# Grams in eight pieces with other work between them, and the odd tile transposed among the lookups

## The chip, the cores and the metric

One core of one Trainium2 chip runs the kernel. The metric is the device time of one execution in microseconds. The kernel before takes 503.4 us, the median of 3 runs (502.38 to 504.44).

## The reference

It is the top of a recommendation model. For each of 2048 samples, 26 ids pick one row of 128 numbers from each of 26 tables; with the sample's 128 dense features that makes 27 vectors. All 351 dot products of different vectors, the dense features, and the dense features once more go through three layers.

```
e = stack([tbl_0[ids[:, 0]], ..., tbl_25[ids[:, 25]]], axis=1)
combined = concatenate([dense[:, None, :], e], axis=1)          # 2048 x 27 x 128
dots = einsum('bfd,bgd->bfg', combined, combined)[:, triu_i, triu_j]
h = concatenate([dense, dots, dense], axis=1)                   # 607 wide
h = maximum(h @ W_top1 + b_top1, 0)                             # 512
h = maximum(h @ W_top2 + b_top2, 0)                             # 256
y = h @ W_top3                                                  # 1
```

## The kernel before, in words

The samples are 16 tiles of 128, taken in 8 pairs of an even and an odd tile. Everything is kept transposed: `feats` holds, for both tiles of a pair, the 128 dimensions on partitions and 27 columns for each sample. Columns come by three ways.

The 16 larger tables are *gathered*: GpSimd issues one indirect DMA (a gather, L318) for each table and tile, 128 rows into one of three slots of `emb`. A `flip(t, k)` (L330) then transposes group k of four gathered tables on TensorE (L336) into a bank of `flip_ps`, and ScalarE copies it to `feats` (`keep`, L500). The 10 smaller tables are *looked up* without a DMA: VectorE compares the ids with row numbers (`mark`, L536) and TensorE multiplies the tables, split in two parts `hi` and `lo`, with these marks (`look_up`, L354): 172 matmuls a pair in five groups of two tables, which ScalarE copies too (L578). Marks are a ring of 28 chunks, so VectorE can be 28 chunks ahead. The dense column is copied by ScalarE.

A `gram(t, part)` (L362) forms the dot products of a tile: for each sample one small product of its 27 columns with themselves, in single precision two matmuls with a weight load each, 512 instructions a tile, in four quarters of 64 matmuls. VectorE lays the result out (`lay_out`, L505: two transposes L514 and a copy L522), `pair_rows` (L380) transposes it on TensorE into `xT`, and the layers follow for a whole pair: four chunks of the first layer (q 0 to 3, `layer`, L391), two of the second (q 4, 5) and the third, with ScalarE's activations between (L605).

TensorE's order is written out by hand (L443 to L494) and shifts work between pairs: pair i first does its lookups; then the layers of pair i - 1 are woven with the grams of pair i. In the even gram each quarter is followed by one flip of the odd tile (`weave`), and chunks of the first layer stand around them. In the odd gram each quarter is followed by a flip of the next pair's even tile, with the second layer between, and the third after it. For the first three pairs (`EARLY`) the even tile is flipped among the lookups instead. The banks of `flip_ps`, three in all, are used in the order of the list `turns` (L187), which follows TensorE's order; the user of a bank waits until ScalarE has copied what the third before it left. ScalarE has the copies in the same order (L627 to L674).

GpSimd is paced. `places_of` (L211) lists TensorE's steps of a pair with hand-given lengths (1.0 for half a looked-up table, 1.9 for a layer chunk, 0.8 for a gram quarter, 0.7 for a flip), and `pace` (L234) lets a gather wait for the step that lies `PACE_LEAD` = 0.7 of a pair ahead of its even share of the pair. SyncE loads the ids of the next lookups when the marks of this pair are made, and stores the output.

Of the kernel before, what the change touches and what calls it, by code (L numbers as in the profile page):

```python
# [4 lines left out]
P = 128  # L5
# [3 lines left out]
QUAD = 32  # L9
# [11 lines left out]
EARLY = 3  # L21
PACE_LEAD = 0.7
# [26 lines left out]
def tower(nc, dense_columns, ids_by_sample, ids_in_pairs, row_numbers, tables, small_rows, eye, w1_pairs, w1, b1,  # L49
# [32 lines left out]
    assert H1C == 4 and H2C == 2 and GROUPS == 4  # L82

    ctx = ExitStack()
    with ctx:
# [75 lines left out]
        s_gram = sem("gram_quarters")  # L161
# [26 lines left out]
        for i in range(pairs):  # L188
            early = LOOK_FIRST
            turns += [("look", i, k) for k in range(early)]  # L190
            turns += [("flip", 2 * i, k) for k in range(GROUPS)] if i < EARLY else []
            turns += [("look", i, k) for k in range(early, LOOK_GROUPS)]
            turns += [("flip", 2 * i + 1, k) for k in range(GROUPS)]
            turns += [("flip", 2 * i + 2, k) for k in range(GROUPS)] if EARLY <= i + 1 < pairs else []
# [16 lines left out]
        def places_of(i):  # L211


            places = [(s_looked, HALVES * i + h + 1, 1.0) for h in range(HALVES)]
            layers = [[(s_mm, STEPS * (i - 1) + q + 1, 1.9)] if i else [] for q in range(STEPS)]

            def woven(t, part, with_flip):
                flips = [(s_flip, GROUPS * (t + 1) + part + 1, 0.7)] if with_flip else []
                return [(s_gram, 4 * t + part + 1, 0.8)] + flips

            places += layers[0] + woven(2 * i, 0, True) + layers[1] + woven(2 * i, 1, True) + woven(2 * i, 2, True)
            places += layers[2] + woven(2 * i, 3, True) + layers[3] + layers[4]
            for part in range(4):
                places += woven(2 * i + 1, part, EARLY <= i + 1 < pairs) + (layers[5] if part == 1 else [])
            return places + layers[6]
# [98 lines left out]
        def _(pe):  # L324
# [37 lines left out]
            def gram(t, part):  # L362
# [10 lines left out]
                for n in range(QUAD // 4 * part, QUAD // 4 * (part + 1)):  # L373
# [17 lines left out]
            def layer(i, q):  # L391

                bank = mlp_ps[:, q % 2, 0:2 * P]
                if q != 1 and (i or q):

                    pe.wait_ge(s_act, STEPS * i + max(q - 1, 0))
                if q < H1C:
                    for c in range(CHUNKS):
                        nc.tensor.matmul(bank, w1p_sb[0:CHUNK, c, q * P:(q + 1) * P],  # L399
                                         xT[0:CHUNK, c, :, :], start=(c == 0), stop=False)  # L400
                    last = nc.tensor.matmul(bank, w1d_sb[:, q * P:(q + 1) * P],  # L401
                                            dense_sb[:, i % DENSE_PAIRS, :], start=False, stop=True)
                else:
                    for c in range(H1C):
# [5 lines left out]
                last.then_inc(s_mm, 1)  # L410

            def first_layer(i, chunks=range(H1C)):
                for q in chunks:
                    if q == 0:

                        pe.wait_ge(s_xT, 2 * i + 2)
                    layer(i, q)

            def second_layer(i, chunks=range(H2C)):
                for q in chunks:  # L420
                    layer(i, H1C + q)

            def third_layer(i):
                for c in range(H2C):
# [4 lines left out]
                last.then_inc(s_mm, 1)  # L429
# [7 lines left out]
            def weave(t, parts):  # L437

                for part in parts:
                    gram(t, part)  # L440
                    flip(t + 1, part)
# [3 lines left out]
            for i in range(pairs):  # L445
# [7 lines left out]
                if i == 0:  # L453
                    weave(0, range(4))
                    for part in range(4):
# [15 lines left out]
                if i < last:  # L471
                    second_layer(i - 1, range(0, 1))
                    for part in range(4):
# [10 lines left out]
            gram(tiles - 1, 0)  # L484
            gram(tiles - 1, 1)
            pair_rows(tiles - 2)
            gram(tiles - 1, 2)
            gram(tiles - 1, 3)
            second_layer(last - 1)
            pair_rows(tiles - 1)  # L490
            third_layer(last - 1)
            first_layer(last)
            second_layer(last)
# [10 lines left out]
        def _(dve):  # L504
            def lay_out(t):  # L505
# [3 lines left out]
                dve.wait_ge(s_gram, 4 * (t + 1))  # L509
# [223 lines left out]
```

## Time and profile before

| | |
|---|---|
| median of 3 runs | 503.4 us |
| profiled execution | 505.97 us |
| its span, first to last instruction | 504.1 us |
| instructions | 13947 |
| TensorE matmul busy | 400.2 us (79%) |
| GpSimd busy | 276.5 us (55%) |
| VectorE busy | 253.4 us (50%) |
| ScalarE busy | 138.4 us (27%) |
| mean granted TensorE clock | 0.905 |

A busy share is over the whole span. PE is TensorE's matmuls and PEld its weight loads, which overlap them; DVE is VectorE, ACT ScalarE, POOL GpSimd. Matmuls are pipelined and their ends are modelled, so the distance between starts tells more than a row's duration. The granted clock is 1.0 at 2.4 GHz and 0.5 at 1.2 GHz. "issue" as a releaser is idle time that ended without any wait that the profile shows. In the views of time, us count from the span's start.

### The profile page before, as it was taken

Reading aid. Unit: us, or ns where it says so; the run is one execution under the profiler, and the core shown is the slowest. Engines: PE = TensorE matmul, PEld = TensorE weight load, DVE = VectorE, ACT = ScalarE, POOL = GpSimd, SP = SyncE. Lnnn points to the kernel's source line nnn. Section 1 sums busy time; section 2 is a strip of 40 time slices with the busy share of each in tenths; the row PEclk is TensorE's granted clock in tenths of the full one; section 3 lists DMA queues with packets and bytes.
Section 4 is the critical chain, followed back from the end, with each engine's and each line's share of the span. In section 5 each row is a group of like instructions: output and inputs, shape, how many; then the busy total and the mean of one; then the engine's idle time right before and its main releaser. Section 6 shows DMA issues by size and latency. Waiting matters only on the chain.

```text
span 504.1 us, 13947 instructions
## 1 busy us (share of the span) xinstructions
PE 400.2 (79%) x6192; PEld 344.1 (68%) x6192; DVE 253.4 (50%) x748; ACT 138.4 (27%) x195; POOL 276.5 (55%) x260
## 2 busy tenths in 40 slices
PE   1616766993678888799878988799778988799988
PEld 1516755993467886698666976599566966589866
DVE  4927831880056822678064931678055841669110
ACT  3305311240121523231322322241223323232412
POOL 6765654697357555565556655656456655657000
PEclk9956775798698999899898998999799999989989
DMA  8931431012111121122211131112211131111000
GB/s 276 364 110 33 136 90 39 13 35 92 27 39 34 44 90 37 35 63 61 69 38 39 40 94 34 39 53 78 55 43 29 43 100 34 35 43 27 3 3 1
DMA packets 13677, 31.72 MB, mean 63 GB/s; under 512 B 5301, under 2 KB 6205, under 8 KB 13618
## 3 DMA queue, kind: packets, MB, share of 16 engines
q0 software_dynamic: 8192, 16.79, 12.3%
q1 hardware_dynamic: 5426, 14.04, 7.8%
q8 instruction: 49, 0.80, 0.7%
q14 instruction: 10, 0.08, 0.1%
HBM read 30.81 MB, written 0.01 MB: 61 GB/s over the span
## 4 chain that ended last, share of the span: by engine, by line
PE 72%; issue 13%; another core or an unknown queue 5%; DVE 3%; ACT 3%; DMA 2%; SPq 1%; ACTq 0%
PE flip_ps L354 29%; PE gram_ps L376 14%; PE mlp_ps L399 9%; PE flip_ps L336 8%; PE mlp_ps L408 6%; DVE marks L536 3%; PE mlp_ps L401 3%; DMA w_sb<-small_rows 2%; PE mlp_ps L427 2%; PE pairs_ps L387 1%; ACT feats L578 1%; ACT hi L630 1%; SPq L249 1%; ACT feats L500 0%
## 5 line engine op out<-in xcount | busy, mean ns | idle before, releaser
L318 POOL DMA_INDIRECT emb<-tbl,idx x256 | 276.3, 1079 | 188.4 <-issue 58.9
L536 DVE TENSOR_SCALAR marks<-id_cols,row_no 125x256 fp32r<-125x256 int16 x688 | 202.9, 370 | 34.2 <-remote 17.9
L354 PE MATMUL flip_ps<-marks,hi 125*128 125x256 f32 x688 | 175.8, 294 | 25.5 <-issue 22.6
L354 PE MATMUL flip_ps<-marks,lo 125*128 125x256 f32 x688 | 172.3, 289 | 7.4 <-issue 7.3
L354 PEld LDWEIGHTS flip_ps<-marks,hi 125*128 125x128 f32 x688 | 135.9, 198 | 32.1 <-issue 23.5
L354 PEld LDWEIGHTS flip_ps<-marks,lo 125*128 125x128 f32 x688 | 136.0, 198 | 9.1 <-issue 9.0
L376 PE MATMUL gram_ps<-feats 128*27 128x27 f32 x4096 | 74.3, 199 | 64.3 <-issue 62.9
L514 DVE STREAM_TRANSPOSE dots<-gram_ps 128x864 f32<-128x864 f32 (+1 forms) x32 | 25.3, 829 | 190.3 <-PE gram_ps L376 190.3
L376 PEld LDWEIGHTS gram_ps<-feats 128*27 128x27 f32 x4096 | 56.6, 111 | 92.2 <-issue 89.2
L578 ACT COPY feats<-flip_ps 128x512 f32<-128x512 f32 x40 | 46.8, 1170 | 156.2 <-PE flip_ps L354 92.9
L500 ACT COPY feats<-flip_ps 128x512 f32<-128x512 f32 x64 | 45.2, 717 | 109.1 <-PE flip_ps L336 103.4
L399 PE MATMUL mlp_ps<-xT,w1p_sb 117*128 117x256 f32 x192 | 51.5, 408 | 0.5 <-ACT y_sb L613 0.5
L336 PE MATMUL flip_ps<-ident,emb 128*128 128x128 f32 x256 | 45.6, 308 | 4.2 <-ACT feats L578 3.8
L605 ACT ACTIVATE hT<-mlp_ps,b_sb 128x256 f32<-128x256 f32 x48 | 22.8, 474 | 69.3 <-PE mlp_ps L401 33.6
L399 PEld LDWEIGHTS mlp_ps<-xT,w1p_sb 117*128 117x128 f32 x192 | 37.2, 206 | 5.5 <-ACT xT L598 1.0
L336 PEld LDWEIGHTS flip_ps<-ident,emb 128*128 128x128 f32 x256 | 30.0, 152 | 7.5 <-ACT feats L578 4.5
L408 PE MATMUL mlp_ps<-hT,w_sb 128*128 128x256 f32 x128 | 33.5, 411 | 0.0
L408 PEld LDWEIGHTS mlp_ps<-hT,w_sb 128*128 128x128 f32 x128 | 26.3, 211 | 4.0
L401 PE MATMUL mlp_ps<-dense_sb,w1d_sb 128*128 128x256 f32 x64 | 20.3, 400 | 0.0
L401 PEld LDWEIGHTS mlp_ps<-dense_sb,w1d_sb 128*128 128x128 f32 x64 | 13.1, 205 | 2.1
L522 DVE COPY pair_dots<-dots 128x351 f32<-128x351 f32 x16 | 12.4, 772 | 0.6
L598 ACT COPY xT<-pairs_ps 117x384 f32<-117x384 f32 x16 | 8.3, 522 | 11.8 <-PE pairs_ps L387 11.8
(23 smaller groups left out, 64.4 us busy)
## 6 DMA issues: line engine op xcount, KB each, us to landing
id_cols<-ids_in_pairs SPq DMA_DIRECT2D x7, 640.0 KB
emb<-tbl,idx POOLq DMA_INDIRECT x256
feats<-small_rows SPq DMA_DIRECT2D x5, 512.0 KB, 5.5
dense_sb<-dense_columns SPq DMA_DIRECT2D x4, 256.0 KB
w1p_sb<-w_pairs SPq DMA_DIRECT2D x1, 702.0 KB
hT<-small_rows SPq DMA_DIRECT2D x1, 640.0 KB
w1p_sb<-small_rows SPq DMA_DIRECT2D x1, 640.0 KB
dots<-small_rows SPq DMA_DIRECT2D x1, 640.0 KB
```

The lines of the kernel that those rows point to most:

```text
L318: nc.gpsimd.indirect_dma_start(emb[:, v, (f - 1) * P:f * P], None, tables[order[f - 1]][:, :], bass.IndirectOffsetOnAxis(ap=idx[:, t, orde ...
L336: last = nc.tensor.transpose(flip_ps[:, m % FLIP_BANKS, (f - 1) % GROUP, :], emb[:, v, (f - 1) * P:f * P], ident[:, :])
L354: last = nc.tensor.matmul(flip_ps[:, m % FLIP_BANKS, 2 * (s % 2):2 * (s % 2) + 2, :], part[s][0:R[s], half * x + c, :], marks[0:R[s], MARK ...
L376: last = nc.tensor.matmul(gram_ps[QUAD * j:QUAD * j + F, n, 0:F], row, row, start=True, stop=True)
L399: nc.tensor.matmul(bank, w1p_sb[0:CHUNK, c, q * P:(q + 1) * P], xT[0:CHUNK, c, :, :], start=(c == 0), stop=False)
L401: last = nc.tensor.matmul(bank, w1d_sb[:, q * P:(q + 1) * P], dense_sb[:, i % DENSE_PAIRS, :], start=False, stop=True)
L408: last = nc.tensor.matmul(bank, w2_sb[:, c, (q - H1C) * P:(q - H1C + 1) * P], h1T[:, c, :], start=(c == 0), stop=(c == H1C - 1))
L500: copy(feats[:, u, :, 1 + GROUP * k:1 + GROUP * k + n], flip_ps[:, m % FLIP_BANKS, 0:n, :].rearrange("d f p -> d p f")).then_inc(s_kept[u], 1)
L514: nc.vector.transpose(dots[:, g0 * QUAD:(g0 + n) * QUAD].rearrange("p (g f) -> p g f", f=QUAD), gram_ps[:, :, 0:n].rearrange("p n g -> p g ...
L536: last = nc.vector.tensor_scalar(marks[0:R[s], MARKS_AT[h] + c, :], id_cols[0:R[s], s, :], row_no[0:R[s], s, half * x + c:half * x + c + 1 ...
L578: nc.scalar.copy(feats[:, :, :, f:f + n].rearrange("d u p f -> d f u p"), flip_ps[:, m % FLIP_BANKS, 0:2 * n, :].rearrange("d (f u) p -> d ...
L605: nc.scalar.activation(h[:, c, :], mlp_ps[:, q % 2, 0:2 * P], ACT.Relu, bias=b[:, c:c + 1]).then_inc(s_act, 1)
```

## The change

The gram of a tile is cut into eight pieces of 32 matmuls. Between them stand parts of the layers, which `layer` and `third_layer` can now do chunk by chunk, so that after each piece comes other work. From the fourth pair on (i >= 3) the odd tile's group k - 1 is flipped after lookup group k of its own pair, not within the even gram. ScalarE's copies, the order of the banks and the places for the pacing follow, with other lengths: 1.15 for half a looked-up table, 0.4 for a piece, and a lead of 0.75. In the first pair the even gram keeps its flip after every two pieces; the last odd gram is eight pieces in a row with the paired rows after the fourth, as before. The core of the diff:

```diff
-PACE_LEAD = 0.7
+PACE_LEAD = 0.75
+PIECES = 8
...
         for i in range(pairs):
             early = LOOK_FIRST
-            turns += [("look", i, k) for k in range(early)]
+            if i >= EARLY:
+                for k in range(LOOK_GROUPS):
+                    turns += [("look", i, k)] + ([("flip", 2 * i + 1, k - 1)] if k else [])
+            else:
+                turns += [("look", i, k) for k in range(early)]
...
+            def looks(h):
+                return s_looked, HALVES * i + h + 1, 1.15
+            def piece(t, part):
+                return s_gram, PIECES * t + part + 1, 0.4
...
-                for n in range(QUAD // 4 * part, QUAD // 4 * (part + 1)):
+                for n in range(QUAD // PIECES * part, QUAD // PIECES * (part + 1)):
...
-            def layer(i, q):
+            def layer(i, q, parts=range(4)):
...
             def looking_up(i, groups=range(LOOK_GROUPS)):
                 for k in groups:
                     look_up(i, k)
                     if i and k == 1:
                         pair_rows(2 * i - 1)
+                    if i >= EARLY and k:
+                        flip(2 * i + 1, k - 1)
...
+            def even_gram(i):
+                def odd_flip(k):
+                    if i < EARLY:
+                        flip(2 * i + 1, k)
+                layer(i - 1, 0)
+                gram(2 * i, 0)
+                odd_flip(0)
+                layer(i - 1, 1, range(0, 1))
+                gram(2 * i, 1)
+                layer(i - 1, 1, range(1, 3))
+                gram(2 * i, 2)
+                odd_flip(1)
+                layer(i - 1, 1, range(3, 4))
+                gram(2 * i, 3)
+                layer(i - 1, 2, range(0, 2))
+                gram(2 * i, 4)
+                odd_flip(2)
+                layer(i - 1, 2, range(2, 3))
+                gram(2 * i, 5)
+                layer(i - 1, 2, range(3, 4))
+                layer(i - 1, 3, range(0, 1))
+                gram(2 * i, 6)
+                odd_flip(3)
+                layer(i - 1, 3, range(1, 2))
+                gram(2 * i, 7)
+                layer(i - 1, 3, range(2, 4))
+            def odd_gram(i):
+                def next_flip(k):
+                    if i + 1 >= EARLY:
+                        flip(2 * i + 2, k)
+                layer(i - 1, 4, range(0, 2))
+                gram(2 * i + 1, 0)
+                next_flip(0)
+                layer(i - 1, 4, range(2, 3))
+                gram(2 * i + 1, 1)
+                pair_rows(2 * i)
+                layer(i - 1, 4, range(3, 4))
+                gram(2 * i + 1, 2)
+                next_flip(1)
+                layer(i - 1, 5, range(0, 1))
+                gram(2 * i + 1, 3)
+                layer(i - 1, 5, range(1, 3))
+                gram(2 * i + 1, 4)
+                next_flip(2)
+                layer(i - 1, 5, range(3, 4))
+                gram(2 * i + 1, 5)
+                third_layer(i - 1, range(0, 1))
+                gram(2 * i + 1, 6)
+                next_flip(3)
+                gram(2 * i + 1, 7)
+                third_layer(i - 1, range(1, 2))
...
-                first_layer(i - 1, range(0, 1))
-                weave(2 * i, range(0, 1))
-                first_layer(i - 1, range(1, 2))
-                weave(2 * i, range(1, 3))
-                first_layer(i - 1, range(2, 3))
-                weave(2 * i, range(3, 4))
-                first_layer(i - 1, range(3, H1C))
+                even_gram(i)
                 if i < last:
-                    second_layer(i - 1, range(0, 1))
-                    for part in range(4):
-                        gram(2 * i + 1, part)
-                        if i + 1 >= EARLY:
-                            flip(2 * i + 2, part)
-                        if part == 0:
-                            pair_rows(2 * i)
-                        if part == 1:
-                            second_layer(i - 1, range(1, 2))
-                    third_layer(i - 1)
+                    odd_gram(i)
```

## Rows read from the trace of the kernel before

**Rows 1.** The page: its chain by engine, and the group of gathers.

```profile
PE 72%; issue 13%; another core or an unknown queue 5%; DVE 3%; ACT 3%; DMA 2%; SPq 1%; ACTq 0%
...
L318 POOL DMA_INDIRECT emb<-tbl,idx x256 | 276.3, 1079 | 188.4 <-issue 58.9
```

**Rows 2.** The waits of TensorE over the whole span.

```profile
PE gram_ps L376 <- issue: 62.9, 103, 6.0
```

**Rows 3.** Windows: lookups (216.2, 388.1, 445.6) and phases, busy us and counts by engine, clock, DMA.

```profile
183.90:216.20 32.30, 26.10 (x601) 20.33 (x599) 11.71 (x33) 9.99 (x16) 17.16 (x18) 0.95 0.13 35
216.20:239.10 22.90, 22.45 (x177) 21.29 (x177) 18.65 (x60) 6.00 (x7) 14.05 (x15) 1.00 0.22 62
239.10:274.40 35.30, 28.20 (x601) 21.06 (x599) 12.59 (x34) 10.01 (x16) 19.70 (x19) 0.91 0.18 50
...
296.10:330.10 34.00, 26.66 (x600) 20.19 (x600) 11.78 (x33) 10.03 (x17) 18.68 (x18) 0.95 0.18 52
...
352.30:388.10 35.80, 27.28 (x600) 20.87 (x600) 11.78 (x33) 9.99 (x17) 19.45 (x19) 0.90 0.17 47
388.10:410.60 22.50, 22.09 (x176) 21.20 (x177) 18.22 (x60) 5.96 (x7) 14.12 (x15) 1.00 0.19 53
410.60:445.60 35.00, 27.14 (x600) 20.15 (x599) 11.81 (x33) 10.01 (x17) 19.49 (x19) 0.95 0.18 50
445.60:466.60 21.00, 21.00 (x176) 20.94 (x177) 17.65 (x60) 5.96 (x8) 14.31 (x10) 1.00 0.13 35
466.60:483.40 16.80, 15.15 (x564) 12.55 (x562) 2.34 (x3) 6.33 (x10) 0.00 (x0) 0.99 0.01 3
```

**Rows 4.** Timeline of TensorE in the last pair: start, us, what.

```profile
466.40 1.46 PE L399 MATMUL mlp_ps<-xT,w1p_sb 117*128 117x256 f32 x6
...
468.22 0.74 PE L376 MATMUL gram_ps<-feats 128*27 128x27 f32 x64
468.89 0.66 PE L336 MATMUL flip_ps<-ident,emb 128*128 128x128 f32 x4
...
478.44 1.30 PE L376 MATMUL gram_ps<-feats 128*27 128x27 f32 x128
479.66 0.59 PE L387 MATMUL pairs_ps<-ident,pair_dots 128*117 128x128 f32 x3
```

**Rows 5.** Timeline of TensorE in the phase of pair 5, odd gram.

```profile
381.92 0.59 PE L376 MATMUL gram_ps<-feats 128*27 128x27 f32 x46
382.82 0.27 PE L376 MATMUL gram_ps<-feats 128*27 128x27 f32 x6 [0.31 <-issue]
383.58 0.26 PE L376 MATMUL gram_ps<-feats 128*27 128x27 f32 x5 [0.49 <-issue]
...
385.20 0.66 PE L336 MATMUL flip_ps<-ident,emb 128*128 128x128 f32 x4
385.78 0.74 PE L376 MATMUL gram_ps<-feats 128*27 128x27 f32 x64
...
387.04 1.02 PE L427 MATMUL mlp_ps<-hT,w_sb 128*1 128x256 f32 x4
```

**Rows 6.** Timeline of GpSimd in the same phase; a row is one gather.

```profile
371.72 0.95 POOL L318 DMA_INDIRECT emb<-tbl,idx  x1 [1.73 <-PE flip_ps L336]
...
375.68 0.94 POOL L318 DMA_INDIRECT emb<-tbl,idx  x1 [0.52 <-issue]
378.70 3.32 POOL L318 DMA_INDIRECT emb<-tbl,idx  x1 [2.08 <-PE flip_ps L336]
382.32 0.95 POOL L318 DMA_INDIRECT emb<-tbl,idx  x1 [0.30 <-issue]
383.57 0.95 POOL L318 DMA_INDIRECT emb<-tbl,idx  x1 [0.30 <-issue]
386.62 0.95 POOL L318 DMA_INDIRECT emb<-tbl,idx  x1 [2.11 <-PE flip_ps L336]
```

**Rows 7.** The page: VectorE's two transposes of a tile.

```profile
L514 DVE STREAM_TRANSPOSE dots<-gram_ps 128x864 f32<-128x864 f32 (+1 forms) x32 | 25.3, 829 | 190.3 <-PE gram_ps L376 190.3
```

More of the change, by code:

```diff
@@ L211, in places_of, with part_of_layers, flips @@
         def places_of(i):
[L214 to L222, printed above, removed]
-            for part in range(4):
-                places += woven(2 * i + 1, part, EARLY <= i + 1 < pairs) + (layers[5] if part == 1 else [])
-            return places + layers[6]
+            def looks(h):
+                return s_looked, HALVES * i + h + 1, 1.15
+            def part_of_layers(q):
+                return [(s_mm, STEPS * (i - 1) + q + 1, 1.9)] if i else []
+            def piece(t, part):
+                return s_gram, PIECES * t + part + 1, 0.4
+            def flips(t, k):
+                return [(s_flip, GROUPS * t + k + 1, 0.7)] if t % 2 or EARLY <= t // 2 < pairs else []
+            even, odd, following = 2 * i, 2 * i + 1, 2 * i + 2
+            places, behind = [], [flips(odd, k) if i < EARLY else [] for k in range(GROUPS)]
+            for h in range(HALVES):
+                places += [looks(h)] + (flips(odd, h // 4 - 1) if i >= EARLY and h > 4 and h % 4 == 3 else [])
+            places += part_of_layers(0) + [piece(even, 0)] + behind[0] + [piece(even, 1), piece(even, 2)] + behind[1]
+            places += part_of_layers(1) + [piece(even, 3), piece(even, 4)] + behind[2] + [piece(even, 5)]
+            places += part_of_layers(2) + [piece(even, 6)] + behind[3] + [piece(even, 7)] + part_of_layers(3)
+            places += [piece(odd, 0)] + flips(following, 0) + [piece(odd, 1)] + part_of_layers(4)
+            places += [piece(odd, 2)] + flips(following, 1) + [piece(odd, 3), piece(odd, 4)] + flips(following, 2)
+            places += part_of_layers(5) + [piece(odd, 5), piece(odd, 6)] + flips(following, 3)
+            return places + [piece(odd, 7)] + part_of_layers(6)
         reached = []
@@ L389, in pair_rows @@
                 last.then_inc(s_pairs, 1)
-            def layer(i, q):
+            def layer(i, q, parts=range(4)):
                 bank = mlp_ps[:, q % 2, 0:2 * P]
-                if q != 1 and (i or q):
+                if q == 0 and 0 in parts:
+                    pe.wait_ge(s_xT, 2 * i + 2)
+                if q != 1 and (i or q) and 0 in parts:
                     pe.wait_ge(s_act, STEPS * i + max(q - 1, 0))
[L397 to L404, printed above, removed]
+                for c in parts:
+                    if q < H1C and c < CHUNKS:
+                        last = nc.tensor.matmul(bank, w1p_sb[0:CHUNK, c, q * P:(q + 1) * P],
+                                                xT[0:CHUNK, c, :, :], start=(c == 0), stop=False)
+                    elif q < H1C:
+                        last = nc.tensor.matmul(bank, w1d_sb[:, q * P:(q + 1) * P],
+                                                dense_sb[:, i % DENSE_PAIRS, :], start=False, stop=True)
+                    else:
                         if q == H1C:
@@ L409, in layer, with third_layer @@
                                                 h1T[:, c, :], start=(c == 0), stop=(c == H1C - 1))
[L410 to L424, printed above, removed]
+                if 3 in parts:
+                    last.then_inc(s_mm, 1)
+            def third_layer(i, parts=range(H2C)):
+                for c in parts:
                     pe.wait_ge(s_act, STEPS * i + H1C + c + 1)
@@ L428, in third_layer @@
                                             start=(c == 0), stop=(c == H2C - 1))
-                last.then_inc(s_mm, 1)
+                if H2C - 1 in parts:
+                    last.then_inc(s_mm, 1)
             def looking_up(i, groups=range(LOOK_GROUPS)):
@@ L435, in looking_up, with grams @@
                         pair_rows(2 * i - 1)
[L437 to L441, printed above, removed]
+                    if i >= EARLY and k:
+                        flip(2 * i + 1, k - 1)
+            def grams(t, part):
+                gram(t, part)
+                flip(t + 1, part // 2)
+                gram(t, part + 1)
+            def even_gram(i):
[49 more added lines that the diff above has]
+                third_layer(i - 1, range(1, 2))
             pe.wait_ge(s_zeroed, 1)
@@ L453, in _ @@
                 if i == 0:
-                    weave(0, range(4))
-                    for part in range(4):
+                    for part in range(0, PIECES, 2):
+                        grams(0, part)
+                    for part in range(PIECES):
                         gram(1, part)
@@ L505, in lay_out @@
             def lay_out(t):
-                dve.wait_ge(s_gram, 4 * (t + 1))
+                dve.wait_ge(s_gram, PIECES * (t + 1))
                 if t:
@@ L621, in keep_lookups @@
                         keep_pairs(2 * i - 1)
+                    if i >= EARLY and k:
+                        keep(2 * i + 1, k - 1)
             def keep_all(t, groups=range(GROUPS)):
```

42 lines of the change are left out of this document (22 added, 20 removed).

## The prediction

> **What bounds the kernel now.** I began with the chain that ended last: 72% of it is TensorE and 13% is "issue", time in which nothing that the profile shows is waited for [rows 1]. So TensorE sets the end, and the question is why it idles. The waits of TensorE answer in one line: 62.9 us in 103 waits stand ahead of the gram matmuls (L376), all put down to "issue" [rows 2]. Cut by stage [rows 3], a pair has two halves: the lookups (21 to 23 us) and the rest of the pair, which I call the phase: four chunks of the first layer, two of the second, the third, two grams and eight transposed groups. The five phases of pairs 2 to 6 take 32.3, 35.3, 34.0, 35.8 and 35.0 us.
>
> What a phase would take without idling is read where it runs freely. In the last pair [rows 4] a layer chunk takes 1.82 us to the next gram (466.40 to 468.22), a gram quarter 0.67 us to the next operation (468.22 to 468.89), and a double quarter 1.22 us (478.44 to 479.66). So 64 gram matmuls cost 0.55 us and each change to a gram and back some 0.12 us. A flip takes 0.58 us (385.20 to 385.78) [rows 5], the third layer 1.0 us [rows 5], and rows paired 0.5 us [rows 4]. A free phase is 6 x 1.82 + 8 x 0.67 + 8 x 0.58 + 1.0 + 0.5 = 22.4 us. The five phases are 60.4 us over that, the four of pairs 3 to 6 12.6 us each.
>
> Where it goes is seen in one quarter [rows 5]: from 381.92 46 matmuls run through, then 6, 5 and more come at starts 0.75 us apart. Each matmul has a weight load, so 46 are 92 instructions that were ready, and after that about 12 instructions arrive per 0.76 us (382.82 to 383.58), 16 per us. Yet at 385.78 all 64 go through at once. GpSimd's rows beside it [rows 6] show the difference: a gather starts at 382.32, where the gap begins, another at 383.57, and none between 384.5 and 386.62. From 371.72 to 375.68 there are four in a row. In the last pair, whose gathers are all done, GpSimd has no instruction in 466.6 to 483.4 [rows 3], and neither the quarter at 468.22 nor the double one at 478.44 shows a gap [rows 4]. I read this as: from shortly after a gather's start until some 1.3 us later TensorE gets its instructions at 16 per us; otherwise as fast as it uses them. This link is inferred from times that coincide; no row names a releaser.
>
> The Trainium skill, Runtime: NRT & Kernel Launch, section Instruction fetch mechanics, speaks against it: instruction fetch is hidden there, since the sequencer dispatches more slowly than its memory fills. By that rule the gaps would belong to dispatch itself and cutting grams smaller would save nothing. The trace disagrees in part: 64 matmuls with their loads passed in 0.55 us in the last pair [rows 4].
>
> **The change, part by part.** *Grams in eight pieces.* A piece has 32 matmuls, 64 instructions: fewer than the 92 that stood ready, of which I take 85 for an average. The gaps shown begin after the 46th matmul, so a piece itself fits. Behind it comes 0.4 to 1.3 us of layers or flips, which use few instructions (a chunk 16 in 1.82 us, a flip 8 in 0.58 us). With the odd flips gone a free phase is 20.1 us, plus eight more changes at 0.12 = 1.0, so 21.1 us with 1,170 instructions or so: 57 per us. One gather slows the supply for 1.3 us, in which 74 are wanted and 85 + 21 are there: no gap. With n gathers in a row, 1.25 us apart (382.32 to 383.57) [rows 6], the queue runs dry after 85 / (57 - 16) = 2.07 us, and of what is left of 1.25 n + 0.05 us, 41 / 57 = 0.72 is lost: 0.35 us for two, 1.25 for three, 2.15 for four. The seven gathers of rows 6 from 371.72 to 383.57 stand as four, one, two: 2.5 us, 0.36 us each.
>
> *Pacing.* GpSimd waits for signals from TensorE at places that the kernel weighs by hand. The new weights give the lookups with their flips 25.8 of 48.3 units (before 20 of 45.3), so of 32 gathers 15 instead of 18 fall in the phase; the rows show 18 and 19 [rows 3]. 15 x 0.36 = 5.4 us of gaps stay, and I leave 1.0 us for the lower clock and single waits (the granted clock of these phases is 0.90 to 0.95 [rows 3]). So the excess falls from 12.6 to 6.4 us: 4 x 6.2 = **-24.8 us** for pairs 3 to 6. Pair 2 keeps its odd flips in the phase; of its 9.9 us I take **-4.5**; for pair 1, whose phase also waits for weights, **-3.5**. Bounds for all of this: nothing saved, and all but 1 us of each excess, 4 x 11.6 + 8.9 + 8 = -63. The value sits in the middle because both kinds of quarter stand in the rows, gapped and clear.
>
> *More changes between kinds of matmul*: 8 x 0.12 = 1.0 us a pair for pairs 1 to 6 and half in pair 7: **+6.3**. It is on the path; bounds 0 (hidden in gaps that remain) and +7.
>
> *Odd flips among the lookups, pairs 3 to 7.* Four flips, 2.3 us, leave the phase (counted above in the free phase: 22.4 to 20.1) and enter the lookups. Pure lookups take 21.0 us in pair 7 but 22.9 and 22.5 in pairs 3 and 6 [rows 3], since TensorE there catches up with VectorE's marks. Flips give VectorE 2.3 us more, which hides that wait. As the free phase already gave the 2.3 us back, the lookups must take them as a cost: 5 x 2.3 = 11.6; the phase's fall by 2.3 in pairs 3 to 6 and in 7 is the same 11.6, so the move is zero but for the hidden wait: 1.9 and 1.5 us over pair 7 in these two, of which I take 1 a pair for the four: **-4**. Bounds: -7, and +3 if a flip waits. What it could wait for: its gathers, due a quarter pair (some 14 us) before the lookups start for group 0, which is flipped a fifth of a pair into them; and its bank, which ScalarE empties in 1.2 us while a lookup group takes over 4. Behind a waiting flip stand the next lookups on TensorE, and behind those VectorE, whose marks reuse their buffer. I see no such wait at this lead; SyncE's loads hang on the same marks and run earlier, not later.
>
> *VectorE.* The last odd piece now ends nearer to the next lookups. Laying out begins with two transposes of 0.829 us in the mean [rows 7], with 28 chunks of marks already made, so nothing. The odd gram waits for the even one's two transposes, 1.66 us, covered by half a layer 3 and half a layer 4, 1.8 us: nothing, save in the last pair, where half a layer 3 (0.9 us) is all: **+0.9**.
>
> Sum: -24.8 - 4.5 - 3.5 + 6.3 - 4 + 0.9 = **-29.6 us**, made on an execution of 505.97 us (span 504.1). That stands 2.6 us above the median 503.4, no stage of it being special, so I set the difference against the median: **474 us**.
>
> **The rivals.** (a) *The gaps go altogether.* If any other work refills the queue, as the flip before 385.78 seems to [rows 5], only 1 us a phase stays: -63 + 6.3 - 4 + 0.9, about 443, and with a tail of waits 448. For it: no gap shown starts before the 46th matmul. Against: the four gathers in a row. 0.17.
> (b) *Gathers crowd.* 32 gathers at 1.08 us [rows 1] plus 0.30 idle [rows 6] are 44 us of a pair forecast at 51: nearly continuous. With 20 in the phase at 0.5 us each, the excess is 11, and pairs 3 to 6 save 1.6 each: -6.4 - 2 - 1 - 4 + 7.2, about 497. 0.13.
> (c) *Slower: the supply, not the burst, is the bound.* The place is the gap between two pieces: of 85 instructions a piece leaves 21, the quarter chunk and the next piece want 68, and if the missing 47 do not arrive within the 0.85 us of piece and quarter chunk, the second piece waits as the second half of the quarter did. It decides from a supply below 55 per us there, and the 16 per us in gathers is below it. Then no gap goes, only moves, and the changes (+6.3), the last wait (+0.9) and flips that find VectorE no later come on top: about 510. Against: a layer's own instructions are few, so its time is free refill. 0.08; this is what the skill's rule would give.
> (d) *Nothing*: half a gain eaten by the changes, within 0.5%. 0.05.
>
> **The numbers.** The forecast itself has 0.57. Faster by over 0.5% holds it, (a) and (b): 0.87; same 0.05; slower 0.08. (0.5% is about what a measurement of this kernel can tell from no change.) The range takes in (a) and most of (b): 448 to 497.
>
> **What would show it.** Right: the waits for "issue" ahead of gram matmuls fall from 62.9 to about 30 us; phases of pairs 3 to 6 near 27.5 us and lookups near 23.4; few gaps in single gathers, those left where three or four gathers follow each other. Wrong: gaps now before the 20th matmul of a piece (c), 20 or more gathers in the phase (b), or TensorE waiting ahead of a flip in the lookups for a gather or for ScalarE.

## The result and the profile after

The changed kernel takes 490.27 us, the median of 10 runs (485.68 to 496.9), beside 503.42 us for the kernel before in the same rounds: a ratio of 0.9723 [0.9686, 0.9761]. This ratio and all below compare the fast runs of both kernels, without executions that lie over 1.5% above a kernel's fastest; the medians take in all. The profiled execution took 490.42 us with a span of 488.5, 15.6 us less than that of before. So it is faster by 2.8%, where 5.9% was forecast.

The page of the kernel after, its chain by engine and its group of gathers (as in [rows 1]):

```profile
PE 79%; issue 15%; DVE 4%; another core or an unknown queue 1%; ACT 1%
...
L334 POOL DMA_INDIRECT emb<-tbl,idx x256 | 261.1, 1020 | 180.3 <-PE gram_ps L392 55.3
```

The waits of TensorE in the kernel after (as in [rows 2]): total us, times, longest.

```profile
PE flip_ps L370 <- issue: 41.8, 36, 11.0
PE gram_ps L392 <- issue: 27.9, 48, 4.0
```

The wait that the change aims at fell from 62.9 to 27.9 us. But the one ahead of the lookups is now 41.8 us in 36 waits; it was 29.8 in 14. Of these, 33.3 us stand ahead of pair 1 (28.6 before), and 8.5 us in the lookups of pairs 3 to 6; before, those of all pairs from pair 1 on had 1.2 us. These are the windows of the kernel after by stage, lookups and phase in turn, from pair 1; the columns are those of [rows 3].

```profile
91.30:119.70 28.40, 25.68 (x193) 25.39 (x192) 21.93 (x73) 8.46 (x11) 15.80 (x17) 0.88 0.20 60
119.70:148.10 28.40, 24.09 (x585) 16.68 (x583) 9.93 (x31) 7.06 (x12) 17.54 (x15) 1.00 0.14 37
...
202.30:233.80 31.50, 27.60 (x191) 25.91 (x191) 20.15 (x61) 7.54 (x11) 20.39 (x22) 0.84 0.22 59
233.80:264.20 30.40, 26.01 (x586) 18.09 (x584) 10.34 (x32) 7.26 (x13) 14.89 (x16) 0.94 0.19 54
264.20:289.40 25.20, 23.61 (x193) 22.84 (x193) 19.70 (x61) 7.84 (x11) 16.18 (x17) 1.00 0.24 69
289.40:317.10 27.70, 23.81 (x584) 16.29 (x582) 9.70 (x31) 7.58 (x13) 18.05 (x14) 0.99 0.13 34
317.10:345.50 28.40, 26.58 (x190) 25.30 (x191) 20.04 (x61) 7.73 (x10) 17.58 (x19) 0.89 0.25 70
345.50:374.70 29.20, 25.95 (x587) 17.76 (x585) 10.39 (x32) 7.33 (x13) 14.39 (x16) 0.94 0.16 46
374.70:399.90 25.20, 23.51 (x193) 22.79 (x193) 19.77 (x61) 7.72 (x11) 16.16 (x17) 1.00 0.23 69
399.90:429.40 29.50, 25.74 (x585) 17.62 (x583) 10.38 (x32) 7.45 (x13) 14.40 (x16) 0.94 0.15 38
```

The x of a window counts a gather on its border too, so a number of gathers in the text can differ by one from it. Read by halves, the phases of pairs 3 to 6 fell from 35.0 us in the mean to 29.2. But the lookups of these pairs, 31.5, 25.2, 28.4 and 25.2 us, were 22.3 in the mean before and hold only 2.3 us of moved flips. From the start of pair 3 to that of pair 7 it is 227.1 us (429.4 - 202.3) where it was 229.4 (445.6 - 216.2): the part that the change is about gained 2.3 us. Most of the 15.6 us came from pair 1, which went from 68.6 to 56.8 us. Before, pair 1 looked like this in the windows:

```profile
90.60:115.40 24.80, 24.47 (x193) 23.94 (x193) 20.45 (x73) 8.36 (x11) 19.15 (x8) 0.93 0.13 44
115.40:159.20 43.80, 27.67 (x584) 20.71 (x583) 10.75 (x32) 7.25 (x12) 24.71 (x24) 0.81 0.14 37
```

In its lookups GpSimd is busy for 19.15 us with eight gathers only, and then 24 fall in the phase. The timeline of GpSimd before shows one of the eight (start, us, idle time before):

```profile
94.83 13.97 POOL L318 DMA_INDIRECT emb<-tbl,idx  x1 [3.82 <-PE flip_ps L354]
109.11 0.95 POOL L318 DMA_INDIRECT emb<-tbl,idx  x1 [0.30 <-issue]
```

and that of VectorE before, what goes on beside it:

```profile
93.72 14.27 DVE L536 TENSOR_SCALAR marks<-id_cols,row_no 125x256 fp32r<-125x256 int16 x54
```

A gather of 13.97 us ends 0.81 us after an unbroken run of 54 marks has ended (107.99); I call such a gather held. The kernel after has the same thing, smaller, ahead of the lookups of pair 3. GpSimd's timeline:

```profile
195.94 6.00 POOL L334 DMA_INDIRECT emb<-tbl,idx  x1 [2.13 <-issue]
202.24 0.94 POOL L334 DMA_INDIRECT emb<-tbl,idx  x1 [0.30 <-issue]
203.49 0.95 POOL L334 DMA_INDIRECT emb<-tbl,idx  x1 [0.30 <-issue]
...
213.63 0.94 POOL L334 DMA_INDIRECT emb<-tbl,idx  x1 [0.30 <-issue]
...
253.08 1.01 POOL L334 DMA_INDIRECT emb<-tbl,idx  x1 [1.08 <-PE flip_ps L352]
254.76 1.03 POOL L334 DMA_INDIRECT emb<-tbl,idx  x1 [0.68 <-PE gram_ps L392]
256.50 1.01 POOL L334 DMA_INDIRECT emb<-tbl,idx  x1 [0.71 <-PE gram_ps L392]
```

VectorE's timeline of the same kernel, two runs of marks:

```profile
193.67 7.44 DVE L592 TENSOR_SCALAR marks<-id_cols,row_no 125x256 fp32r<-125x256 int16 x28
...
251.87 7.85 DVE L592 TENSOR_SCALAR marks<-id_cols,row_no 125x256 fp32r<-125x256 int16 x28
```

The gather of 195.94 ends at 201.94, again 0.83 us after the run of 28 marks (201.11). The gathers that its wait has held back then follow 1.25 us apart, ten in a row, and TensorE's timeline in these lookups becomes thin:

```profile
207.49 0.28 PE L370 MATMUL flip_ps<-marks,lo 125*128 125x256 f32 x1
...
208.74 0.28 PE L370 MATMUL flip_ps<-marks,lo 125*128 125x256 f32 x1
209.45 0.38 PE L370 MATMUL flip_ps<-marks,hi 125*128 125x256 f32 x1 [0.43 <-DVE marks L592]
...
210.89 0.58 PE L370 MATMUL flip_ps<-marks,lo 125*128 125x256 f32 x1 [0.44 <-issue]
211.27 0.41 PE L370 MATMUL flip_ps<-marks,hi 125*128 125x256 f32 x1
211.48 0.41 PE L370 MATMUL flip_ps<-marks,lo 125*128 125x256 f32 x1
...
214.44 0.56 PE L370 MATMUL flip_ps<-marks,hi 125*128 125x256 f32 x1 [1.05 <-issue]
```

Until 207.49 these matmuls start 0.12 us apart; after it a few come every 0.7 us. So lookups starve as grams do, once gathers stand in a long row. The waits are not all of it: from 211.27 on even neighbours start 0.21 us apart. The granted clock of these lookups is 0.84 and of those of pair 5 0.89, where pairs 4 and 6 have 1.00. By 0.84 some 10 of the 31.5 us ran at 1.2 GHz (an estimate, 2 x 0.16 x 31.5); the lower clock came after TensorE had begun to idle between matmuls.

Most gathers that begin beside marks are not held. In the kernel after, 3 were held, and 76 others that began within a run of twelve or more marks took 1.12 us at most; in the kernel before it was 8, and 67 that took 1.07 at most. The held ones of both end 0.12 or 0.81 to 0.83 us after a run. Beside the second run above three gathers passed (253.08, 254.76, 256.50), and there the 28 marks took 7.85 us where they took 7.44 beside the held gather, 0.14 us more for each that passed. What decides whether a gather is held, the rows do not show.

The Trainium skill, SBUF — State Buffer, section Who interferes with whom, has GpSimd and VectorE's two-port modes, which tensor_scalar can enter, share a port pair as a lock, so that GpSimd can't write the descriptors of its DMAs, and another kind of DMA (HWDGE) is to be used instead. That one of the two engines waits for the other agrees with the held gathers (they end 0.81 and 0.83 us after the marks) and with the longer run beside those that passed; the hold lasts for the whole run, 28 or 54 instructions. Whether these marks run in such a mode no run here shows.

### The profile page after: what moved, and what is told of

It is laid out like the page before. It is cut to its first block, busy times and chain, and to the rows that moved or that the text cites. A ratio compares the mean times of both kernels' runs of the same rounds, so it can differ in the third digit from the quotient of the medians.

```text
span 488.5 us, 13947 instructions
## 1 busy us (share of the span) xinstructions
PE 402.1 (82%) x6192; PEld 335.9 (69%) x6192; DVE 253.5 (52%) x748; ACT 134.1 (27%) x195; POOL 261.3 (53%) x260
## 4 chain that ended last, share of the span: by engine, by line
PE 79%; issue 15%; DVE 4%; another core or an unknown queue 1%; ACT 1%
PE flip_ps L370 35%; PE gram_ps L392 13%; PE mlp_ps L418 10%; PE flip_ps L352 7%; PE mlp_ps L427 6%; PE mlp_ps L421 3%; DVE marks L592 3%; PE pairs_ps L403 1%; PE mlp_ps L436 1%; DVE lo L600 1%; ACT feats L634 0%; DVE dots L570 0%; ACT feats L556 0%; DVE gram_ps L603 0%
## 5 line engine op out<-in xcount | busy, mean ns | idle before, releaser
L334 POOL DMA_INDIRECT emb<-tbl,idx x256 | 261.1, 1020 | 180.3 <-PE gram_ps L392 55.3
L592 DVE TENSOR_SCALAR marks<-id_cols,row_no 125x256 fp32r<-125x256 int16 x688 | 203.3, 371 | 43.7 <-remote 28.4
L370 PE MATMUL flip_ps<-marks,hi 125*128 125x256 f32 x688 | 181.6, 300 | 30.3 <-issue 27.6
L370 PE MATMUL flip_ps<-marks,lo 125*128 125x256 f32 x688 | 178.0, 295 | 14.6 <-issue 14.2
L370 PEld LDWEIGHTS flip_ps<-marks,hi 125*128 125x128 f32 x688 | 139.7, 203 | 38.2 <-issue 34.6
L370 PEld LDWEIGHTS flip_ps<-marks,lo 125*128 125x128 f32 x688 | 139.8, 203 | 16.8 <-issue 16.8
L392 PEld LDWEIGHTS gram_ps<-feats 128*27 128x27 f32 x4096 | 53.9, 109 | 74.1 <-issue 72.5
L392 PE MATMUL gram_ps<-feats 128*27 128x27 f32 x4096 | 72.2, 197 | 32.3 <-issue 27.9
L418 PE MATMUL mlp_ps<-xT,w1p_sb 117*128 117x256 f32 x192 | 57.6, 414 | 0.5 <-ACT y_sb L669 0.5
L352 PE MATMUL flip_ps<-ident,emb 128*128 128x128 f32 x256 | 42.9, 293 | 5.9 <-ACT feats L634 3.0
L418 PEld LDWEIGHTS mlp_ps<-xT,w1p_sb 117*128 117x128 f32 x192 | 33.8, 197 | 5.9 <-ACT xT L654 1.0
L427 PEld LDWEIGHTS mlp_ps<-hT,w_sb 128*128 128x128 f32 x128 | 21.8, 190 | 2.1
```

What stands on the lines that cost most here:

```text
L334: nc.gpsimd.indirect_dma_start(emb[:, v, (f - 1) * P:f * P], None, tables[order[f - 1]][:, :], bass.IndirectOffsetOnAxis(ap=idx[:, t, orde ...
L352: last = nc.tensor.transpose(flip_ps[:, m % FLIP_BANKS, (f - 1) % GROUP, :], emb[:, v, (f - 1) * P:f * P], ident[:, :])
L370: last = nc.tensor.matmul(flip_ps[:, m % FLIP_BANKS, 2 * (s % 2):2 * (s % 2) + 2, :], part[s][0:R[s], half * x + c, :], marks[0:R[s], MARK ...
L392: last = nc.tensor.matmul(gram_ps[QUAD * j:QUAD * j + F, n, 0:F], row, row, start=True, stop=True)
L418: last = nc.tensor.matmul(bank, w1p_sb[0:CHUNK, c, q * P:(q + 1) * P], xT[0:CHUNK, c, :, :], start=(c == 0), stop=False)
L427: last = nc.tensor.matmul(bank, w2_sb[:, c, (q - H1C) * P:(q - H1C + 1) * P], h1T[:, c, :], start=(c == 0), stop=(c == H1C - 1))
```

## The experiments

Ratios are against the kernel before in the same rounds, with 95% intervals. The kernel before took 503.42 us in the rounds of the change, 505.79 in those of the first four runs below, 495.9 in those of the next four and 494.65 in those of the last four, the last three sets on three chips. So times of different rounds are compared by ratio and not in us, and windows of different rounds with that reserve.

**One part of the change at a time.** First the eight pieces alone, with the odd flips in the even gram and the pacing of before:

```diff
+MOVED = 99
-PACE_LEAD = 0.75
+PACE_LEAD = 0.7
-                return s_looked, HALVES * i + h + 1, 1.15
+                return s_looked, HALVES * i + h + 1, 1.0
-            if i >= EARLY:
+            if i >= MOVED:
```

(the last edit at each place where an odd flip moves).

> Eight pieces and the parts of layers between them, but the odd tile stays transposed in the even gram for every pair, and the pacing is that of before (1.0 for half a looked-up table, lead 0.7). Theory A (gathers that follow each other starve TensorE wherever they fall, and the new pacing moved them from the phase into the lookups): lookups of pairs 2 to 6 return to those of before (21.7 to 24.7 us), phases of pairs 3 to 6 near 32 us, total about 480 us. Theory B (the transposes among the lookups make the lookups long): the same lookups, but phases only the 2.3 us of the flips above those of the changed kernel, 31.5 us, about 478 us; so this run alone does not part A from B. Theory C (the supply of instructions is conserved: cutting moves gaps and saves none): 490 us or more.

Measured: 1.0056 [0.9948, 1.0164], 514.26 us. The windows of pair 4's phase, and GpSimd's timeline ahead of it:

```profile
283.70:324.20 40.50, 29.91 (x601) 20.59 (x599) 9.83 (x31) 9.69 (x16) 24.19 (x23) 0.79 0.19 54
```
```profile
270.65 11.81 POOL L335 DMA_INDIRECT emb<-tbl,idx  x1 [1.29 <-PE flip_ps L371]
```

A gather held for 11.81 us ahead of a phase of 40.5 us with 22 gathers, at a granted clock of 0.79; the other phases of pairs 1 to 6 take 27.0 to 33.8. The lookups of these pairs, with 23.4 to 27.1 us, are longer than before here too, though no flip has moved into them: it isn't the flips that make them long. The ratio lies far from the 480 us of theory A, which knew nothing of held gathers: six of them, of 4.3 to 11.8 us, stand between the start of pair 2's phase and the lookups of pair 7.

Then the flips alone, on the kernel before, with its quarters and its pacing:

```diff
+            if i >= EARLY:
+                for k in range(LOOK_GROUPS):
+                    turns += [("look", i, k)] + ([("flip", 2 * i + 1, k - 1)] if k else [])
...
+                    if i >= EARLY and k:
+                        flip(2 * i + 1, k - 1)
```

> The kernel before with the odd tile transposed among the lookups from the fourth pair on, grams in quarters, pacing lengths of before. A: lookups of pairs 3 to 6 grow by the 2.3 us of the flips and little more (24 to 25 us), phases fall by 2.3 to 4 us, total 499 to 504 us. B: lookups of pairs 3 to 6 at 26 us or more, total 505 to 515 us. C: as A.

Measured: 1.0052 [0.9993, 1.0110], 508.02 us. Lookups of pairs 3 to 6 take 23.2 to 24.4 us, phases 33.7 to 35.2. The flips cost the lookups 1.7 us in the mean and free 0.9 in the phase; waits ahead of a flip are 1.9 us in the lookups of all four pairs.

Then the pacing, in two ways. In the kernel after with lighter lookups, which by the weights alone gives them fewer gathers:

```diff
-                return s_looked, HALVES * i + h + 1, 1.15
+                return s_looked, HALVES * i + h + 1, 0.8
```

> The changed kernel with one number undone: half a looked-up table weighs 0.8 in the pacing, not 1.15, which puts 14 to 15 gathers of a pair in the lookups as before and 17 to 18 in the phase. A: lookups of pairs 1 to 6 fall by 2 to 4 us each, phases grow by 1 to 2, total 480 to 486 us. B: lookups of pairs 3 to 6 stay at 25 to 31 us and phases grow, total 490 to 496 us. C: 488 to 492 us, gaps only change place.

Measured: 1.0243 [1.0171, 1.0316], 517.95 us. Windows of pair 5:

```profile
330.10:361.70 31.60, 27.28 (x193) 25.87 (x193) 19.81 (x61) 8.15 (x12) 19.95 (x21) 0.84 0.26 74
361.70:388.50 26.80, 23.39 (x585) 16.07 (x584) 9.71 (x31) 7.27 (x13) 16.12 (x12) 1.00 0.12 30
```

Phases of 26.6 to 28.1 us in pairs 3 to 6 are near the forecast, and the lookups take it back: 30.5 to 31.8. The windows of pairs 3 to 6 have 20 or 21 gathers in the lookups and 11 or 12 in the phase, the reverse of the 14 to 15 and 17 to 18 that were expected: what is held ahead of the lookups comes in them. Ahead of each stands a held gather, here of pair 6 in GpSimd's timeline and the marks beside it in VectorE's:

```profile
381.54 6.55 POOL L334 DMA_INDIRECT emb<-tbl,idx  x1 [1.58 <-PE flip_ps L352]
```
```profile
379.83 7.44 DVE L592 TENSOR_SCALAR marks<-id_cols,row_no 125x256 fp32r<-125x256 int16 x28
```

And the kernel before with the change's pacing:

```diff
-PACE_LEAD = 0.7
+PACE_LEAD = 0.75
-            places = [(s_looked, HALVES * i + h + 1, 1.0) for h in range(HALVES)]
+            places = [(s_looked, HALVES * i + h + 1, 1.15) for h in range(HALVES)]
```

> The kernel before with the two numbers of the new pacing alone (1.15 for half a looked-up table, lead 0.75). A: lookups of pairs 1 to 6 grow by 2 to 4 us each, gaps ahead of the gram matmuls fall from 62.9 to 45 to 55 us, total 500 to 510 us. B: lookups as before (21.7 to 24.7 us), total 498 to 503 us. C: total within 1% of before, gaps in the grams fewer and in the lookups more.

Measured: 1.0258 [1.0167, 1.0349], 520.39 us. Without the pieces the pacing is a loss, more than was expected.

**Breaking the run of marks.** Held gathers had now appeared ahead of the longest stages. To test that the run holds them, VectorE waits after each looked-up table (some nine of a pair's 86 marks) until its own last mark is done; nothing else is changed. On the kernel after and on the one before:

```diff
                 last.then_inc(s_marked, 1)
+                if x:
+                    dve.wait_ge(s_marked, g + 1)
```

> The changed kernel with one wait more: after every second half of a looked-up table VectorE waits for its own marks, so that no run of marks is unbroken for more than some 10 chunks (2.6 us). Theory D (a gather that meets an unbroken run of marks is held until the run ends, up to 14 us; the gathers held up then follow each other at 1.25 us, and TensorE starves where that falls): no gather over 3.5 us from pair 1 on, at most 18 gathers in the lookups of a pair, lookups of pairs 3 and 5 (31.6 and 28.4 us) at 26 us or less, total 476 to 485 us. Theory C (supply conserved, holding of gathers irrelevant): same time or a few us slower, 490 to 498 us. Theory B (the flips among the lookups are the cost): lookups of pairs 3 to 6 unchanged.

> The same wait in the kernel before. D: the gather of 14.0 us in pair 1's lookups is gone, pair 1's phase (43.9 us, 24 gathers) falls to 33 to 36 us, total 490 to 497 us; this would show how much of the change's gain is not of its pieces. C: pair 1's phase stays at 40 us or more, total 503 to 510 us.

Measured: after 0.9613 [0.9564, 0.9661], 476.63 us; before 0.9788 [0.9724, 0.9851], 484.51 us. In neither does a gather take over 2.2 us, nor in the four runs with these waits below; in all eight kernels without them some are held, and each of these ends 0.12 to 0.83 us after a run of marks. Windows of pair 1 and pair 5, first of the kernel after with these waits:

```profile
91.60:117.20 25.60, 24.41 (x193) 23.86 (x193) 22.60 (x73) 8.36 (x11) 15.40 (x16) 0.94 0.21 60
117.20:144.20 27.00, 24.24 (x585) 16.97 (x583) 10.71 (x32) 7.03 (x12) 14.40 (x15) 1.00 0.18 47
...
309.30:333.60 24.30, 23.07 (x192) 22.60 (x192) 19.67 (x61) 7.91 (x11) 15.46 (x17) 1.00 0.29 71
333.60:362.20 28.60, 25.00 (x586) 17.01 (x584) 11.21 (x32) 7.44 (x13) 15.14 (x17) 0.98 0.18 48
```

then of the kernel before with them (pair 1's phase, and pair 5):

```profile
113.70:145.00 31.30, 25.61 (x586) 19.46 (x584) 10.96 (x32) 7.27 (x12) 15.47 (x17) 0.89 0.17 47
...
312.40:335.10 22.70, 22.23 (x177) 21.21 (x177) 18.80 (x60) 5.99 (x7) 14.33 (x15) 1.00 0.24 60
335.10:367.40 32.30, 25.39 (x602) 19.37 (x600) 11.94 (x33) 9.79 (x16) 16.39 (x19) 1.00 0.19 54
```

Added waits that save 2.1% of the kernel before (484.51 us beside 495.9) show that its runs of marks cost it that much; that they do so by the held gathers is argued from where the time falls. Pair 1's phase takes 31.3 us beside 43.8; those of pairs 3 to 6 take 32.2 beside 35.0, of which the other rounds may be a part. In the kernel after the lookups of pairs 3 and 5, behind held gathers, fall to 24.6 and 24.3 us, and those of pairs 4 and 6 stay within 0.6 of 25.2. With the held gathers gone on both sides the change is worth 0.9788 - 0.9613 = 1.8% of the time before.

**Without gathers.** From the seventh tile on SyncE loads 128 neighbouring rows of each table in the place of the gather, under the same waits, so those tiles hold other rows than the ids name:

```diff
-            for t in range(tiles):
+            for t in range(PLAIN_FROM):
...
+                    sp.dma_start(emb[:, t % SLOTS, (f - 1) * P:f * P],
+                                 tables[order[f - 1]][P * (t % 7):P * (t % 7) + P, :]).then_inc(s_row[t % SLOTS][k], 16)
```

> The changed kernel, where from the seventh tile on each gather is replaced by a plain load of 128 neighbouring rows of the same table, the same bytes into the same place under the same waits, issued by SyncE; the rows loaded are not those that the ids name. If what starves TensorE is the making of a gather on GpSimd: no gaps over 0.3 us within gram pieces after some 175 us, pairs 3 to 6 at 44 to 47 us each, span 440 to 455 us. If it is the data that arrives: gaps as with gathers, span 480 to 495 us.

> The same replacement in the kernel before. If the making of a gather starves TensorE: pairs 3 to 6 at 43 to 46 us each, gaps ahead of the gram matmuls under 1 us a pair, span 450 to 462 us, and without gathers the pieces are worth nothing or cost some us. If the data: gaps as before, span 495 to 505 us.

Measured, one run each: 432.08 and 432.55 us. Windows of pair 5, of the kernel after and then of the one before:

```profile
283.60:306.00 22.40, 22.40 (x192) 22.35 (x192) 17.53 (x61) 8.01 (x12) 0.00 (x0) 1.00 0.30 95
306.00:327.50 21.50, 21.50 (x586) 15.09 (x584) 9.97 (x32) 7.41 (x13) 0.00 (x0) 1.00 0.17 46
```
```profile
288.70:309.50 20.80, 20.80 (x176) 20.80 (x176) 16.39 (x60) 6.00 (x7) 0.00 (x0) 1.00 0.21 61
309.50:331.30 21.80, 21.80 (x601) 17.56 (x599) 11.08 (x33) 10.01 (x16) 0.00 (x0) 1.00 0.29 85
```

PE is busy for all of each window: not one gap is left, though these loads move as many bytes (46 to 95 GB/s in these windows beside 47 to 62 for pairs 3 to 6 in [rows 3]). So the gaps come with gathers that GpSimd makes; at the time of the prediction the two only coincided. The rows also price the rest: a free pair is 42.6 us before and 43.8 after, so without gathers the pieces only cost their changes, 1.2 us a pair. Whether it is GpSimd's own work or the path that its DMAs take was not separated. That fetch is hidden, as the Trainium skill, Runtime: NRT & Kernel Launch, section Instruction fetch mechanics, has it, fits these two kernels; beside gathers instructions come late, by fetch or by dispatch, which no row tells apart. The transfers themselves are no slower there: in the stretches from pair 3 to pair 6 the 16 KB packets of the instruction queue take 0.9 to 1.5 us each in the kernel before and 0.9 to 1.6 in the one without gathers.

**Parts again, with the runs broken.** The waits of VectorE were added to the pieces with the odd flips left in the even gram, under the change's weights and lead (its expectation speaks of old pacing); to the kernel with the flips alone, under those of before; and to the kernel before with the change's weights and lead.

```diff
+MOVED = 99
...
+                if x:
+                    dve.wait_ge(s_marked, g + 1)
```

> With the runs of marks broken (as in e5 and e6): eight pieces alone, odd flips in the even gram, old pacing. A held gather no longer hides what the pieces are worth. If the pieces carry the change's own gain: gram gaps of pairs 3 to 6 at 4 to 6 us each (9.7 in e6), lookups 22 to 23 us, phases 29.5 to 31 us, time 0.965 to 0.972 of the kernel before. If gaps only move to the changes between pieces (theory C): 0.976 to 0.984, as e6.

> With the runs of marks broken: the odd flips among the lookups alone, grams in quarters, old pacing. If the move is neutral, as forecast: lookups of pairs 3 to 6 longer by 1.5 to 2.3 us than in e6 (22.5), phases shorter by as much, time 0.976 to 0.982. If the flips there cost (theory B): over 0.985. If they help by giving VectorE time: under 0.974.

> With the runs of marks broken: the kernel before with the new pacing numbers alone (1.15, lead 0.75). A gather costs some 0.13 us in the lookups of e6 (1.8 us over the free 20.7 for 14 gathers) and some 0.58 in its phase (10.4 over 21.8 for 18). If that holds, each gather moved into the lookups saves 0.4 us: one to two more a pair, time 0.972 to 0.978. If the pacing without pieces is harmful as in e4: 0.985 or more.

Measured: 0.9602 [0.9526, 0.9678], 474.68 us; 0.9875 [0.9786, 0.9964], 487.04 us; 1.0149 [1.0050, 1.0248], 500.93 us. The first differs from the kernel after with these waits (0.9613) by the place of the flips alone: the move shows no worth. The second leans the other way (0.9875 beside 0.9788, where its expectation has the flips cost something), but the intervals overlap. The third and the first differ by the pieces: 5.5% of the time before, under this pacing; the pieces under the old pacing with the runs broken were not tried. The pacing alone costs 3.6% (1.0149 beside 0.9788), with phases of 35.9 to 38.4 us for the same 14 and 18 gathers. The longest, pair 5's:

```profile
346.20:384.60 38.40, 30.20 (x600) 22.60 (x599) 12.86 (x34) 10.12 (x16) 17.02 (x18) 0.83 0.16 48
```

TensorE's idle time in it is 8.2 us beside 6.9 in the same phase of the kernel before with the waits (32.3 us), and its granted clock 0.83 beside 1.00: a good part of the difference is the clock. Why TensorE idles more with as many gathers stays open.

Last, still fewer gathers in the phase, on the kernel after with the waits:

```diff
-                return s_looked, HALVES * i + h + 1, 1.15
+                return s_looked, HALVES * i + h + 1, 1.35
```

> e5 with half a looked-up table weighed 1.35 in the pacing instead of 1.15: one to two gathers of a pair more go into the lookups (17 to 18, 14 to 15 in the phase). If a gather is cheaper in the lookups as long as it is not one of a long row: 0.952 to 0.960. If the lookups are full with 16 (rows of gathers 1.25 us apart starve them as in e3): 0.962 to 0.972.

Measured: 0.9762 [0.9669, 0.9855], 481.79 us, with 17 gathers in the lookups and 15 in the phase: lookups of 25.8 to 26.2 us, phases of 27.0 to 28.3. In pairs 3 to 6 the lookups lose 1.3 us each and the phases gain 1.1, so the move gains nothing, and the time lies above both ranges expected; pair 1 loses 4.8 us (57.4 beside 52.6). The best versions are the two at 0.96, the pieces with the runs of marks broken; both beat the kernel before and the changed one.

## Why the prediction came out as it did

**Right: where the gaps come from and what pieces do to them.** TensorE's instructions arrive slowly while gathers run, and smaller grams with other work between them lose less: gram waits fell to 27.9 us, where about 30 were forecast. That the total fits is in part luck: 12.4 of the 35.0 us that went stood in the phase of pair 1 (16.0 to 3.6 us), which is told below; in pairs 3 to 6 the waits went from 30.5 to 14.1 us. By the free phases of the runs without gathers (21.9 and 21.4 us in the mean of pairs 3 to 6), the excess of the phases of pairs 3 to 6 fell from 13.1 to 7.8 us, 5.3 a pair; the forecast was 6.2. With the runs of marks broken on both sides, in the same rounds, it is less: from 10.3 to 7.1, 3.2 a pair. What the pieces leave was forecast well (6.4); part of what they were to take away belonged to held gathers and to the clock of these phases (0.90 to 0.95 before, 1.00 with the waits).

**Right: the changes between kinds of matmul.** 1.2 us a pair by the runs without gathers, 1.0 forecast. The flips moved among the lookups show no cost of their own clear of the intervals, as forecast; nor did they gain.

**Wrong: the step on pacing, and with it the hidden wait of the lookups.** The prediction let three gathers of a pair move from the phase into the lookups at no price there, and took 1 us a pair off the lookups besides. It priced a gather by what it does to a gram, and took from [rows 3] that lookups with 14 gathers run almost free. But there is no reserve of time without gathers: the windows after show 17 to 22 gathers in the lookups of pairs 3 to 6, and the lookups take 27.6 us in the mean. That is 5.2 over the free 22.4, where it was 1.6 over the free 20.7: +3.6 us a pair instead of -1. The -1 had a wrong reason too: the lookups of before, with the same marks and no flips among them, take 20.7 us once there are no gathers, so what they had above that was not a wait for VectorE. The sum of the three terms is -5.3 + 3.6 + 1.2 = -0.5 us a pair, 2 us for the four, near the 2.3 us measured; forecast were -6.2 for the phases, -1 for the lookups and +1 for the changes, 24.8 together. (The prediction's 57 instructions per us are 55 by its own 1,170 in 21.1 us; no term hangs on the difference.)

**What stood behind it: held gathers, and the clock.** With the runs of marks broken 16 gathers cost the lookups 2.3 us over the free 22.4, so 2.9 of the 5.2 came with the rows of gathers behind held ones. They stand in pairs 3 and 5 alone, 9.1 and 6.0 us over the free 22.4 beside 2.8 in pairs 4 and 6. In pair 3 3.8 of the 9.1 us are waits of TensorE, and up to 5 are the lower clock that came with the thin stretch (half of the 10 us at 1.2 GHz, an estimate); the prediction left 1.0 us a pair for the clock, in the phase alone. The prediction had one such row on its table, the gather of 3.32 us at 378.70 [rows 6], and did not ask what made it long. An unbroken run of VectorE's marks can hold a gather until it ends, and what was held comes in a row, in the stage that follows. The kernel after still has three such rows, ahead of pairs 2, 3 and 5 (4.8, 6.0 and 6.3 us); with the runs broken its ratio to the kernel before goes from 0.9723 to 0.9613, 1.1%. Pair 1 gained 11.8 us, where 2.5 were forecast, because its 14 us hold no longer occurs. That is not the pieces' doing: it returned in a version of the kernel after with another weight (13.2 us), and breaking the runs removes it from the kernel before too. So 11.8 of the 15.6 us between the two profiled executions are luck, as far as the prediction goes.

**The rivals.** (b), the gathers crowd, came nearest, but not as it had it: 14 to 16 fall in the phase, not 20, and they crowd in the lookups. (a) falls, since with no holds at all some 3 us of gram waits a pair remain (12.2 us in pairs 3 to 6 of the kernel after with the waits). (c), that gaps only move, holds for the changed kernel as a whole in pairs 3 to 6, but not for its reason: the gram waits did go, and others came in the lookups.

**What stays open.** With the runs broken a gather still costs the phase 0.45 us (7.1 us over the free 21.4 for 16) and the lookups 0.14 (2.3 over 22.4 for 16); with 15 and 17 of them, in the last run, it is 0.40 and 0.21, so this is no fixed price. What decides whether a gather is held is not known. Which of GpSimd's steps slows TensorE was not tried alone.

## What to carry to other kernels

When two stages share a supply that a third engine disturbs, price what is moved in the stage that receives it as well, and measure both halves of the loop. A row of an otherwise constant operation that is some times its usual length (here 3 to 14 us of 0.95) is worth following to what ends when it ends, before any other cost is counted. A kernel with indirect DMAs from GpSimd and long runs of small VectorE operations may gain from a wait that breaks the run: here the kernel before gained 2.1% from it, about as much as the whole change added to that (1.8%). After a stretch in which TensorE idles between its matmuls, read the granted clock of the window too: the idle time alone can be less than half of what such a stretch costs (here 3.8 of 9.1 us).

## What the hardware showed that was not expected

A gather can be held until an unbroken run of marks ends (13.97 us in one of 54 marks, 6.00 us in one of 28), and then ends 0.12 or some 0.8 us after it; yet most pass within such runs in about 1 us (76 beside 3 held in the kernel after), and the run is 0.14 us longer for each that passed. Broken by a wait after each looked-up table, the runs hold none, and a gather takes 0.96 to 0.97 us in the mean instead of 1.08 before. While long rows of gathers are made, TensorE's matmuls start in portions 0.7 to 0.76 us apart, in grams [rows 5] and lookups alike; with plain loads of SyncE in their place TensorE shows no gap in 43 us of a pair.
